# A fused Hyena and top-2 expert kernel: the routed rows carry x once, with wider rings and a new order of the work

## The edit

Each routed row held x as a high part (fp32r) and a low part, 259 words; now it holds x itself once, 131 words. The normed rows are written straight into the row buffer, so the ScalarE copy and the VectorE subtraction of each chunk go, and the copy for the second choice is half as wide. In the block loop TensorE transposes 128 columns instead of 256, ScalarE copies 128 columns (the high part), and VectorE makes the low part from the transposed block (`rows_low`); the third of the first three products waits for it, and so does the next transpose. The ring of loaded rows has 12 places instead of 8, that of results 8 instead of 4, each in memory of its own, while the semaphores stay 8 and 4. Two of the first loads are issued earlier. All the order lists are new; there are 43 idle products before stages instead of 59, and 5 before block steps instead of 1.

```diff
-GATE, ID, TOKEN, ROW = 2 * P, 2 * P + 1, 2 * P + 2, 2 * P + 3
+GATE, ID, TOKEN, ROW = P, P + 1, P + 2, P + 3
 DIRECT = 3
-XR_RING, Y_RING = 8, 4
+XR_RING, Y_RING = 12, 8
+XR_SEMS, Y_SEMS = 8, 4
...
-PE_FIRST = [("filter layer 0", 0), ("xn T", 0), ("filter layer 1", 0), ("v", 0), ("w_out centre", 0),
-    ("filter layer 2", 0), ("x1", 0), ("filter taps", 0), ("x0", 0), ("v T", 0), ("filter even", 0),
-    ("filter odd", 0), ("odd", 0), ("split 0", 0), ("even", 0), ("split 1", 0), ("xn T", 1), ("y clear", 0),
-    ("split 2", 0), ("inverse", 0), ("split 3", 0), ("x1", 1), ("o bias", 0), ("o proj", 0), ("v", 1),
-    ("w2 centre 0", 0), ("x0", 1), ("w2 centre 1", 0), ("xn T", 2), ("v T", 1), ("w2 centre 2", 0), ("xf T", 0),
-    ("odd", 1), ("logits", 0), ("w2 centre 3", 0), ("even", 1), ("x1", 2), ("v", 2), ("ranks", 0), ("first block", 0),
-    ("x0", 2), ("inverse", 1), ("o bias", 1), ("o proj", 1), ("xn T", 3), ("x1", 3), ("v", 3), ("v T", 2)]
...
+PE_FIRST = [("filter layer 0", 0), ("xn T", 0), ("x1", 0), ("filter layer 1", 0), ("v", 0), ("w_out centre", 0),
+    ("filter layer 2", 0), ("x0", 0), ("v T", 0), ("filter taps", 0), ("split 0", 0), ("odd", 0), ("even", 0),
+    ("filter even", 0), ("filter odd", 0), ("split 1", 0), ("split 2", 0), ("y clear", 0), ("xn T", 1),
+    ("split 3", 0), ("inverse", 0), ("w2 centre 0", 0), ("o bias", 0), ("x1", 1), ("o proj", 0), ("w2 centre 1", 0),
+    ("v", 1), ("w2 centre 2", 0), ("w2 centre 3", 0), ("v T", 1), ("x0", 1), ("odd", 1), ("even", 1), ("xf T", 0),
+    ("logits", 0), ("xn T", 2), ("inverse", 1), ("v", 2), ("ranks", 0), ("x1", 2), ("o bias", 1), ("o proj", 1),
+    ("x0", 2), ("xn T", 3), ("v T", 2), ("v", 3), ("even", 2), ("xf T", 1), ("x1", 3), ("odd", 2), ("logits", 1),
+    ("x0", 3), ("ranks", 1), ("inverse", 2), ("o bias", 2)]
...
-STEP_IDLE = {7: 1}
-IDLE = {("filter layer 0", 0): 6, ("xn T", 0): 5, ("filter layer 1", 0): 3, ("x0", 1): 1, ("w2 centre 1", 0): 1,
-    ("w2 centre 2", 0): 5, ("x1", 2): 2, ("first block", 0): 2, ("x0", 2): 5, ("o bias", 1): 17, ("o proj", 1): 3,
-    ("x1", 3): 3, ("v", 3): 4, ("v T", 2): 2}
...
+STEP_IDLE = {2: 1, 3: 3, 34: 1}
+IDLE = {("xn T", 0): 6, ("x1", 0): 2, ("w2 centre 3", 0): 4, ("logits", 0): 1, ("xn T", 2): 2, ("ranks", 0): 2,
+    ("o bias", 1): 1, ("o proj", 1): 4, ("x0", 2): 2, ("xn T", 3): 9, ("v", 3): 2, ("logits", 1): 3, ("x0", 3): 4,
+    ("inverse", 2): 1}
...
+        w2T_sb = sb("w2T_sb", [P, NEXP * HID])[:]
...
+        yrow_ring = sb("yrow", [P, Y_RING, P])
+        yrow = [yrow_ring[:, i] for i in range(Y_RING)]
...
+            sp.dma_start(ident_sb[:], ident).then_inc(ld["ident"], 16)
             sp.dma_start(tap_rows_sb[:], tap_rows[:, :, P:3 * P]).then_inc(ld["tap_rows"], 16)
-            sp.dma_start(ident_sb[:], ident).then_inc(ld["ident"], 16)
+            sp.dma_start(tap_rows_x0_sb[:], tap_rows[:, :, 0:P]).then_inc(ld["tap_rows_x0"], 16)
             sp.dma_start(decay_sb[:], decay).then_inc(ld["decay"], 16)
             sp.dma_start(kfwd_sb[:], kfwd).then_inc(ld["kfwd"], 16)
-            sp.dma_start(tap_rows_x0_sb[:], tap_rows[:, :, 0:P]).then_inc(ld["tap_rows_x0"], 16)
...
             def rows_transpose(i):
-                pe.wait_ge(ld_xr[i % XR_RING], 16 * (i // XR_RING + 1))
+                pe.wait_ge(ld_xr[i % XR_SEMS], 16 * (i // XR_SEMS + 1))
                 if i > 0:
-                    pe.wait_ge(xT_done, i)
-                for part in range(2):
-                    own = slice(part * P, (part + 1) * P)
-                    last = nc.tensor.transpose(ps_xT[:, own], xr[i % XR_RING][:, own], ident_sb[:])
-                last.then_inc(xT_mm, 1)
+                    pe.wait_ge(xT_lo_done, i)
+                nc.tensor.transpose(ps_xT[:, 0:P], xr[i % XR_RING][:, 0:P], ident_sb[:]).then_inc(xT_mm, 1)
...
                 nc.tensor.matmul(to[:], a_hi, b_lo, start=False, stop=False)
+                if m == 0:
+                    pe.wait_ge(xT_lo_done, i + 1)
                 nc.tensor.matmul(to[:], a_lo, b_hi, start=False, stop=True).then_inc((h1_mm, h3_mm)[m], 1)
...
-                    normalise("x1", c, xf, lambda j: x_sb[:, c * TILES + j, :], xf_done)
-                if stage == "rows":
+                    normalise("x1", c, xrows[:, c, 0, :, 0:P], lambda j: x_sb[:, c * TILES + j, :], xf_done)
+                if stage == "rows copy":
                     act.wait_ge(xf_done, TILES * (c + 1))
-                    nc.scalar.activation(xrows[:, c, 0, :, 0:P].bitcast(F32R), xf, ACT.Copy).then_inc(rows_hi_done, 1)
...
-                    nc.scalar.activation(xrows[:, c, 1, :, 0:2 * P], xrows[:, c, 0, :, 0:2 * P], ACT.Copy).then_inc(rows_copied, 1)
+                    nc.scalar.activation(xrows[:, c, 1, :, 0:P], xrows[:, c, 0, :, 0:P], ACT.Copy).then_inc(rows_copied, 1)
...
-                nc.scalar.activation(xT[:, i % 2], ps_xT[:, 0:2 * P], ACT.Copy).then_inc(xT_done, 1)
+                nc.scalar.activation(xT[:, i % 2, 0:P], ps_xT[:, 0:P], ACT.Copy).then_inc(xT_done, 1)
...
-                if stage == "rows":
-                    dve.wait_ge(rows_hi_done, c + 1)
-                    nc.vector.tensor_tensor(xrows[:, c, 0, :, P:2 * P], xf, xrows[:, c, 0, :, 0:P],
-                                            ALU.subtract).then_inc(rows_lo_done, 1)
...
+            def rows_low(i):
+                dve.wait_ge(xT_done, i + 1)
+                if i >= 2:
+                    dve.wait_ge(h3_mm, i - 1)
+                nc.vector.tensor_tensor(xT[:, i % 2, P:2 * P], ps_xT[:, 0:P], xT[:, i % 2, 0:P].bitcast(F32),
+                                        ALU.subtract).then_inc(xT_lo_done, 1)
+
             for stage, c in DVE_FIRST:
                 hyena(c, stage)
+            rows_low(0)
             for g in range(LAST):
+                if g + 1 < NB and g + 1 not in FIRST_OF:
+                    rows_low(g + 1)
...
+                if g + 1 in FIRST_OF:
+                    rows_low(g + 1)
```

More of the change, by code:

```diff
@@ L81 @@
-ACT_FIRST = [("w_in hi", 0), ("x norm", 0), ("constants", 0), ("xnT hi", 0), ("filter sin 0", 0), ("high 0", 0),
-    ("filter sin 1", 0), ("high 1", 0), ("w_out centre", 0), ("filter sin 2", 0), ("x1", 0), ("high 2", 0),
-    ("high 3", 0), ("x norm", 1), ("high 4", 0), ("v fold", 0), ("filter spectrum", 0), ("low 0", 0), ("high 5", 0),
[5 rows of a table removed]
[L89 to L96, removed]
@@ L97 @@
-POOL_FIRST = [("x rstd", 0), ("tap matrix 0", 0), ("tap matrix 1", 0), ("tap matrix x0", 0), ("tap matrix 2", 0),
-    ("x rstd", 1), ("even sum", 0), ("x rstd", 2), ("o rstd", 0), ("x rstd", 3), ("ids", 0), ("vx", 1), ("x1 rstd", 0)]
-STEP_IDLE = {7: 1}
-IDLE = {("filter layer 0", 0): 6, ("xn T", 0): 5, ("filter layer 1", 0): 3, ("x0", 1): 1, ("w2 centre 1", 0): 1,
-    ("w2 centre 2", 0): 5, ("x1", 2): 2, ("first block", 0): 2, ("x0", 2): 5, ("o bias", 1): 17, ("o proj", 1): 3,
-    ("x1", 3): 3, ("v", 3): 4, ("v T", 2): 2}
@@ new lines @@
+ACT_FIRST = [("constants", 0), ("x norm", 0), ("w_in hi", 0), ("xnT hi", 0), ("filter sin 0", 0), ("high 0", 0),
+    ("filter sin 1", 0), ("high 1", 0), ("x1", 0), ("w_out centre", 0), ("high 2", 0), ("high 3", 0),
+    ("filter sin 2", 0), ("v fold", 0), ("high 4", 0), ("high 5", 0), ("low 0", 0), ("x norm", 1),
+    ("filter spectrum", 0), ("low 1", 0), ("low 2", 0), ("xnT hi", 1), ("high 6", 0), ("high 7", 0), ("low 3", 0),
+    ("x norm", 2), ("y fold", 0), ("w2 centre 0", 0), ("x1", 1), ("w2 centre 1", 0), ("v", 1), ("w2 centre 2", 0),
+    ("o square", 0), ("v fold", 1), ("w2 centre 3", 0), ("x0", 1), ("x1 norm", 0), ("xfT", 0), ("rows copy", 0),
+    ("xnT hi", 2), ("y fold", 1), ("v", 2), ("x norm", 3), ("x1", 2), ("o square", 1), ("x0", 2), ("xnT hi", 3),
+    ("v fold", 2), ("x1 norm", 1), ("v", 3), ("xfT", 1), ("x1", 3), ("rows copy", 1)]
@@ new lines @@
+DVE_FIRST = [("x moments", 0), ("set-up", 0), ("filter layer 0", 0), ("w_in lo", 0), ("filter layer 1", 0), ("vx", 0),
+    ("b_out lo", 0), ("filter layer 2", 0), ("x moments", 1), ("v fold", 0), ("filter fold", 0), ("low 4", 0),
+    ("x moments", 2), ("filter spectrum", 0), ("even", 0), ("odd", 0), ("odd sum", 0), ("low 5", 0), ("xnT lo", 1),
+    ("low 6", 0), ("low 7", 0), ("gated", 0), ("x moments", 3), ("x1", 1), ("v", 1), ("o + x", 0), ("v fold", 1),
+    ("x0", 1), ("even", 1), ("odd", 1), ("odd sum", 1), ("logits", 0), ("gap", 0), ("xnT lo", 2), ("gates", 0),
+    ("gated", 1), ("slots", 0), ("v", 2), ("x1", 2), ("o + x", 1), ("xnT lo", 3), ("v fold", 2), ("x0", 2),
+    ("even", 2), ("blocks", 0), ("x1", 3), ("odd", 2), ("logits", 1), ("odd sum", 2), ("gap", 1), ("slots", 1),
+    ("gates", 1)]
@@ new lines @@
+POOL_FIRST = [("x rstd", 0), ("tap matrix 0", 0), ("tap matrix 1", 0), ("tap matrix x0", 0), ("tap matrix 2", 0),
+    ("x rstd", 1), ("x rstd", 2), ("ids", 0), ("even sum", 0)]
+STEP_IDLE = {2: 1, 3: 3, 34: 1}
+IDLE = {("xn T", 0): 6, ("x1", 0): 2, ("w2 centre 3", 0): 4, ("logits", 0): 1, ("xn T", 2): 2, ("ranks", 0): 2,
```

(75 more changed lines are left out.)

## The program it belongs to

```python
x = L0_attn_u
x = x + _layernorm(_L0_attn_ref(_layernorm(x), ...))
x = x + _layernorm(_L0_ffn_ref(_layernorm(x), ...))

def _L0_attn_ref(u, ...):
    up = (u @ w_in + b_in).transpose(0, 2, 1)
    uc = conv1d(up, sf_w, causal, width 3, one filter per channel) + sf_b
    x0, x1, v = jnp.split(uc, 3, axis=1)
    k = _implicit_filter(...).T
    v = v * x1
    y = irfft(rfft(v, n=2*l) * rfft(k, n=2*l), n=2*l)[..., :l]
    v = y + v * filt_bias
    return (v * x0).transpose(0, 2, 1) @ w_out + b_out

def _L0_ffn_ref(x, ...):
    probs = softmax(xf @ router_w + router_b)
    top_p, top_i = jax.lax.top_k(probs, 2)
    top_p = top_p / top_p.sum(-1, keepdims=True)
    h = silu(xf @ w1[e]) * (xf @ w3[e])          # 128 -> 512, each expert e
    return sum over the token's two experts of gate * (h @ w2[e])
```

## Baseline

| | before |
|---|---|
| time, median of 3 | 218.39 us (217.7 to 219.83) |
| profiled execution, its own time | 216.51 us |
| its span in the trace | 214.7 us |
| TensorE matmul busy | 191.7 us (89%), 1147 instructions |
| TensorE weight loads busy | 154.2 us (72%) |
| VectorE busy | 123.3 us (57%) |
| ScalarE busy | 122.4 us (57%) |
| GpSimd busy | 103.8 us (48%) |
| mean granted clock of TensorE | 0.977 of full speed |

### Its profile

How to read it: one execution, slowest core, us unless ns; L and a number is a source line. 1 busy time by engine, 2 the same in 40 slices (tenths; PEclk the granted TensorE clock), 3 DMA queues, 4 the chain that set the end, 5 groups by cost and what they waited for, 6 DMA issues and landing times.

```text
span 214.7 us, 4447 instructions
## 1 busy us (share of the span) xinstructions
PE 191.7 (89%) x1147; PEld 154.2 (72%) x1147; DVE 123.3 (57%) x411; ACT 122.4 (57%) x285; POOL 103.8 (48%) x138
## 2 busy tenths in 40 slices
PE   7999998599996689999899997999989999998910
PEld 4745775478863457888788885998879888996910
DVE  3458877759996887988477257222212212269650
ACT  3538559676342733855679654666556666664420
POOL 3522051534577415877566777677423332338130
PEclk9999999999999988999999999999999999999985
DMA  5993085000122300212423324455322124353451
GB/s 151 369 347 113 2 272 198 0 0 0 54 99 76 99 3 0 99 49 73 119 62 102 101 87 120 139 181 153 108 75 70 44 74 106 104 199 73 147 163 49
DMA packets 17925, 22.96 MB, mean 107 GB/s; under 512 B 2711, under 2 KB 13854, under 8 KB 17694
## 3 DMA queue, kind: packets, MB, share of 16 engines
q1 hardware_dynamic: 15040, 16.12, 25.2%
q0 software_dynamic: 2560, 6.34, 8.1%
q10 hardware_dynamic: 302, 0.22, 0.5%
HBM read 15.29 MB, written 8.84 MB: 112 GB/s over the span
## 4 chain that ended last, share of the span: by engine, by line
PE 30%; issue 16%; DMA 13%; DVE 13%; POOL 12%; SPq 6%; ACT 5%; POOLq 1%; DVEq 0%; ACTq 0%
POOL expert_rows L663 6%; DMA expert_out<-decay_sb,xr 5%; PE ps_out L1014 5%; DMA ew_sb<-expert_out 4%; PE ps_h L991 3%; PE ps_h L993 3%; PE ps_h L992 3%; DMA ew_sb<-in_w 3%; PE ps_hT L1002 2%; DMA xr<-expert_rows 2%; PE ps_xT L971 2%; DVE stats_x L1294 2%; ACT tap_rows_sb L1125 2%; POOL expert_out L677 2%; DVE x_sb L1474 1%
## 5 line engine op out<-in xcount | busy, mean ns | idle before, releaser
L1679 DVE TENSOR_TENSOR hid<-ps_h,silu 128x512 f32<-128x512 f32 x35 | 24.2, 690 | 51.2 <-PE ps_h L993 32.6
L677 POOL DMA_INDIRECT expert_out<-decay_sb,xr x32 | 31.6, 989 | 31.8 <-ACT decay_sb L1275 26.7
L663 POOL DMA_INDIRECT expert_rows<-xrows,slots x32 | 32.6, 1019 | 13.5 <-issue 11.3
L1014 PE MATMUL ps_out<-w_sb,kfwd_sb 128*128 x280 | 37.1, 275 | 0.0
L1014 PEld LDWEIGHTS ps_out<-w_sb,kfwd_sb 128*128 128x128 f32 x280 | 34.0, 192 | 0.2 <-issue 0.2
L991 PE MATMUL ps_h<-ew_hi,xT 128*128 x70 | 31.3, 447 | 0.8 <-DVE hid L1679 0.8
L1267 ACT ACTIVATE kfwd_sb<-ps_hT 128x512 f32<-128x512 f32 x35 | 20.9, 598 | 19.2 <-PE ps_hT L1002 19.1
L993 PE MATMUL ps_h<-ew_hi,xT 128*128 x70 | 27.8, 397 | 0.0
L992 PE MATMUL ps_h<-ew_lo,xT 128*128 x70 | 27.6, 394 | 0.0
L1259 ACT ACTIVATE silu<-ps_h 128x512 f32<-128x512 f32 x35 | 21.0, 599 | 8.9 <-PE ps_h L993 8.8
L1039 PE MATMUL ps_xT<-idle_x 128*128 128x512 f32 x59 | 19.7, 467 | 3.2 <-ACT w_sb L1211 1.9
(11 more groups left out here) (288 smaller groups left out, 349.4 us busy)
## 6 DMA issues: line engine op xcount, KB each, us to landing
xr<-expert_rows SPq DMA_DIRECT2D x35, 129.5 KB, 2.1
ew_sb<-in_w SPq DMA_DIRECT2D x8, 256.0 KB, 5.3
ew_sb<-expert_out SPq DMA_DIRECT2D x3, 512.0 KB, 4.2
x_sb<-in_x SPq DMA_DIRECT2D x4, 256.0 KB, 5.1
xr<-in_w SPq DMA_DIRECT2D x1, 1024.0 KB, 5.1
out_x<-x_sb SPq DMA_DIRECT2D x3, 256.0 KB, 3.5
expert_rows<-in_pads SPq DMA_DIRECT2D x4, 129.5 KB
kfwd_sb<-in_kfwd SPq DMA_DIRECT2D x1, 512.0 KB, 5.8
```

The source lines that it names most:

```text
L663: nc.gpsimd.indirect_dma_start(xd, bass.IndirectOffsetOnAxis(slots[:, c, k, j:j + 1], axis=0), xrows[:, c, k, j, :], None, bounds_check=NE ...
L677: nc.gpsimd.indirect_dma_start(yd, bass.IndirectOffsetOnAxis(xr[i % XR_RING][:, ID:ID + 1].bitcast(U32), axis=0), yrow[i % Y_RING], None, ...
L1014: last = nc.tensor.matmul(ps_out[:, 0:P], hidT[:, i % 2, f * P:(f + 1) * P], w2_flat[:, f * P:(f + 1) * P], start=(f == 0), stop=(f == FT ...
L1679: nc.vector.tensor_tensor(hid[:, g % 2], ps_h3[:], silu[:, g % 2], ALU.mult).then_inc(hid_done, 1)
```

## A guess before measuring

TensorE was taken to bound the kernel where the blocks run. Sum: 218.4 - 3.9 (transposes) - 2.4 (idle products) - 1.1 (shorter waits) + 1.2 (subtraction at batch starts) = 212.2 us, range 206.5 to 217.0.

## On the chip

The kernel now needs 0.79% more time.

| | before | after |
|---|---|---|
| time, median of 26 runs each | 218.02 us | 220.13 us |
| ratio, 95% interval | | 1.0079 (1.0051 to 1.0106) |
| profiled execution, its own time; its span | 216.51; 214.7 us | 219.44; 217.6 us |
| TensorE matmul busy, instructions | 191.7 us, 1147 | 188.8 us, 1100 |
| TensorE without a matmul (span less busy) | 23.0 us | 28.8 us |

A forecast was written before the change was run, and what follows sets the result against it.

The forecast's parts named there:

- a transpose per block: In the block loop on TensorE: one transpose fewer in each of 35 blocks, about 0.11 us each, 3.9 us gained.
- the subtraction per block: On VectorE: perhaps 0.3 us each, hidden in the last batch, but 1.2 us lost over four batch starts.
- fewer idle products: On TensorE, mostly before the blocks: idle products fall from 60 to 48, about 0.2 us each, 2.4 us gained.
- shorter waits: Chunk rows' copy and subtraction leave the path to the sends, wider rings free row loads: 1.1 us gained.
- The strongest way named to the other side: First three batches: third product waits 0.4 us for VectorE's subtraction in 21 blocks, 8.4 us back, 220.6 us; slower overall 0.10.
- The end: From 200 to 215 us, a chain of result loads and norms, expected to stay unchanged.

## Review

### Why the prediction was wrong

The times of the kernels that settle it (us, medians; each against its own runs of the kernel before, 217.7 to 218.7):

| | old order | new order |
|---|---|---|
| old rows | 218.0 (the kernel before) | 229.3 with wide rings, 246.1 with small |
| new rows and wide rings, subtraction left out | 213.4 | 219.2 |
| new rows and wide rings with the subtraction | 224.7 | 220.1 (the change) |

**Main cause.** The new order of the work costs what the new rows gain. With the subtraction left out, the new rows and rings in the old order took 213.4 us, 2.1% under the kernel before; with the new order lists, their idle products among them, and nothing else changed they took 219.2 us. In that step TensorE's time without a matmul grew by 7.3 us over the span, 6.3 of them between 40 us and the first block. The subtraction adds about 1 us to 220.1. So the sum that the runs give is 218.0 - 4.6 for rows and rings + 5.8 for the order + 0.9 for the subtraction = 220.1 us. The two costs depend on each other: with the subtraction in, the old order took 224.7 us, and there the new order gains 4.5 us.

**Right: the narrower rows save TensorE a transpose per block.** 0.11 us each, 3.9 us in all, were forecast; the step in the last batch went from 2.93 to 2.84 us, 0.09 each, or 3.2 us if each of the 35 blocks gains as much. With the old order and no subtraction the rows and rings, with the new load order, were worth 4.6 us (2.1% of 218.0).

**Right in size: the subtraction per block.** It was put at about 0.3 us an instruction, hidden in the last batch, and 1.2 us in all at the starts of batches. One takes 0.29 us, leaving it out of the changed kernel saves about 1 us, and the waits at the first blocks get 1.3 us shorter.

**Wrong: fewer idle products and shorter waits (2.4 and 1.1 us of gain).** This is the step that failed. The forecast read the 45 idle products between 40 and 72 us as room that a new order would fill with work, and its sum counted each one less as a gain, though it said that this holds only where work or shorter waits take their place; the 1.1 us of shorter waits were worked out from no row. The idle products' busy time did fall, from 20.2 to 17.0 us over the span, but TensorE's time without any matmul rose from 23.0 to 28.8 us, most of it (4.1 to 9.1 us) between 40 us and the first block. What counts is the pause, and whether the order shortens it was not in the list of idle products. It was in the work of the other engines, which was not followed: with more chunk stages ahead of the first block on TensorE, each stage waits for its chunk's chain through VectorE, ScalarE and GpSimd (2.4 us at the second chunk's ranks, 1.5 us until VectorE had taken up the third chunk's spectrum products, 1.3 us for the second chunk's GpSimd product). VectorE's instructions ended 6.7 of the 9.1 us. The granted clock in this stretch was 0.92, before the change 1.00, so part of it ran at 1.2 instead of 2.4 GHz. That the pauses lowered it isn't shown: with the old order and no subtraction the clock reads 0.91 from 40 to 60 us as well, and TensorE is busy for 19.95 of these 20 us (second value below; the clock is third from the end).

```profile
40.00:60.00 20.00, 19.95 (x113) 16.67 (x113) 14.71 (x51) 11.31 (x22) 8.54 (x10) 0.91 0.03 11
```

The time of the products that do work stayed at 171.6 to 171.7 us, though 35 transposes had gone.

**The strongest way named to the other side was real, but in another kernel.** Late subtractions behind a busy VectorE were to cost 8.4 us and give 220.6 us. That this comes so near the measured 220.1 is luck, since in the changed kernel the subtraction costs about 1 us. With the old order the late subtractions do come: with the subtraction the kernel took 224.7 us, without it 213.4, 11 us apart, and TensorE waited 8.3 us for it directly (6.7 and 1.6 us), where without it the same transposes waited 2.5 us for ScalarE's copy; the rest of the 11 us wasn't traced. The first time, ScalarE's copy was done at 72.38 us and the subtraction started at 74.21, behind three chunk jobs. The Trainium skill, in Perfetto Trace Analysis (section on the Tensor Engine Instruction), says that VectorE's, ScalarE's and GpSimd's queues are strictly first in, first out; the trace agrees with these 1.8 us. So the new order does do something: it brings the price of the subtraction from 11 us to 1, and costs 6 us otherwise. Whether the old order with the first subtraction in a better place would beat both wasn't tried.

**The end was forecast unchanged.** From VectorE's last silu product to the end it took 16.1 us before (198.6 to 214.7) and 14.5 after (203.1 to 217.6), a gain of 1.6 us.

**What stays open.** Of the 6 us of the new order, about 1 us is the start without filler: six idle products at the very start brought the time of the changed kernel to 218.6 us, at the edge of the noise. The rest wasn't pinned on one stage. Moving the first chunk's residual and logits forward on ScalarE and VectorE made 222.7 us, and starting the first block ahead of the second chunk's ranks made 222.7 us as well, with a wait of 5.3 us for the block's rows. The rows come 11 us later than before the change (loaded from 79.18 us on, against 67.85) for two reasons: the first scatter goes out 6.1 us later, and between the second and the third GpSimd spends 5.8 us on other chunks' work that its list puts there; a list with the scatters together wasn't tried. How much of the gain is due to the rings alone wasn't separated in the old order.

### What to carry to other kernels

Fixed orders on several engines are tuned together with the work they order: taken apart, the new order with the old rows cost 5 to 13%, the new rows with the old order 3%, and the two together 0.8%. So a new instruction on a busy engine is priced by what stands ahead of it in that engine's queue, not by its duration (0.29 us of subtraction cost 0.3 us a block in one order and 0.03 in the other). And don't count removed idle products as time gained: look at how long the engine has neither work nor filler before and after.

### What the runs showed that was not expected

Six products that compute nothing, put at the very start, made the kernel about 1 us faster: with them the first projection's six products took 2.84 us, without them 3.67. The other traces agree: 2.74 us in the three other kernels that have the six, 3.54 to 4.98 us in the five others that don't. The granted clock in the profile's rows reads 1.00 there in both kernels, so this is seen only in the durations: the first six idle products of 512 columns took 2.93 us, the next six 1.66. The Trainium skill, in TensorE: Matmul & The Clock Gate (section What's actually happening), says that the slow clock is the default state and that activity lifts it; the durations here agree.
